# A recommender tower on one core: ten tables looked up by matmul instead of eight, and the first layer of one tile placed between quarters of the next tile's Gram products

**Trace summary.** One profiled execution on the slowest core, in us unless ns is written; L12 is line 12 of the kernel. 1 busy time (PEld: TensorE's weight loads), 2 busy tenths in 40 slices (PEclk: granted clock), 3 DMA queues, 4 the chain that ended last, 5 costly groups with the idle time before them and its releaser, 6 DMA issues.

```text
span 127.7 us, 3365 instructions
## 1 busy us (share of the span) xinstructions
PE 95.5 (75%) x1474; PEld 79.6 (62%) x1474; DVE 52.4 (41%) x104; ACT 50.9 (40%) x83; POOL 81.8 (64%) x79
## 2 busy tenths in 40 slices
PE   6959291799979998693199699348586994677992
PEld 3536280677847886482199597357466984567891
DVE  1389938407999692233401044401030152014211
ACT  4375894548829931036311063122016112403120
POOL 2288977978888897878777878777778787000000
PEclk9999999769999999999657999995555599689999
DMA  1999987382097995212121212121212121000000
GB/s 52 258 277 283 248 237 217 80 246 62 21 266 217 224 282 167 67 46 62 41 59 49 65 48 62 41 51 51 64 49 60 42 67 41 21 5 5 0 0 0
DMA packets 6686, 13.20 MB, mean 103 GB/s; under 512 B 1863, under 2 KB 2889, under 8 KB 6672
## 3 DMA queue, kind: packets, MB, share of 16 engines
q1 hardware_dynamic: 4224, 8.01, 23.2%
q0 software_dynamic: 2304, 4.72, 13.8%
q10 hardware_dynamic: 144, 0.26, 0.8%
HBM read 12.98 MB, written 0.00 MB: 102 GB/s over the span
## 4 chain that ended last, share of the span: by engine, by line
POOL 53%; PE 18%; issue 18%; DMA 8%; POOLq 1%; DVE 1%
POOL rows L270 53%; PE h_full_ps L402 6%; PE gram_ps L356 5%; DMA rows<-in_tbl,ids_sb 4%; DMA ids_sb<-in_ids_gathered 4%; PE h_ps L323 2%; PE last_bank_ps L323 1%; PE last_bank_ps L311 1%; POOLq L74 1%; PE h_ps L333 1%; PE pairs_ps L311 1%; PE h_full_ps L343 1%; DVE h_t L569 0%; PE pairs_ps L382 0%; DVE y L575 0%
## 5 line engine op out<-in xcount | busy, mean ns | idle before, releaser
L270 POOL DMA_INDIRECT rows<-in_tbl,ids_sb x72 | 81.1, 1126 | 25.8 <-issue 21.3
L549 DVE TENSOR_SCALAR one_hot<-lookup_ids,row_number 125x512 fp32r<-125x512 int32 x52 | 21.6, 487 | 7.5 <-PE h_full_ps L294 3.8
L356 PE MATMUL gram_ps<-feats 128*32 128x27 f32 x1024 | 14.8, 209 | 6.3 <-issue 5.1
L290 PE MATMUL h_full_ps<-one_hot,table_high 125*128 125x512 f32 x64 | 18.5, 413 | 0.0
L356 PEld LDWEIGHTS gram_ps<-feats 128*32 128x32 f32 x1024 | 12.8, 125 | 8.8 <-issue 7.8
L294 PE MATMUL h_full_ps<-one_hot,table_low 125*128 125x512 f32 x64 | 18.1, 407 | 0.0
L198 ACT COPY feats<-pairs_ps 128x512 f32<-128x512 f32 x8 | 8.4, 1047 | 23.5 <-PE pairs_ps L311 23.5
L402 PE MATMUL h_full_ps<-pairs_t,w_pairs_sb 117*128 117x128 f32 x96 | 15.3, 321 | 0.0
L294 PEld LDWEIGHTS h_full_ps<-one_hot,table_low 125*128 125x128 f32 x64 | 12.9, 201 | 3.0
L402 PEld LDWEIGHTS h_full_ps<-pairs_t,w_pairs_sb 117*128 117x128 f32 x96 | 14.5, 236 | 0.2 <-issue 0.2
L290 PEld LDWEIGHTS h_full_ps<-one_hot,table_high 125*128 125x128 f32 x64 | 11.9, 193 | 2.3
(11 more groups left out here) (44 smaller groups left out, 87.9 us busy)
## 6 DMA issues: line engine op xcount, KB each, us to landing
table<-in_tbl SPq DMA_DIRECT2D x8, 448.0 KB
lookup_ids<-in_ids_looked_up SPq DMA_DIRECT2D x7, 256.0 KB, 4.5
rows<-in_tbl,ids_sb POOLq DMA_INDIRECT x72, 2.7
w_pairs_sb<-in_w_pairs SPq DMA_DIRECT2D x1, 702.0 KB
w_sb<-in_W_top SPq DMA_DIRECT2D x1, 512.0 KB
w_dense_sb<-in_w_dense SPq DMA_DIRECT2D x1, 512.0 KB
table<-in_tbl SPq DMA_DIRECT2D x8, 52.0 KB
lookup_ids<-in_ids_looked_up ACTq DMA_DIRECT2D x1, 256.0 KB, 4.4
```

What stands on the lines that cost most here:

```text
L270: nc.gpsimd.indirect_dma_start(out=rows[place][:, slot, :], out_offset=None, in_=gathered_tables[slot], in_offset=bass.IndirectOffsetOnAxi ...
L290: nc.tensor.matmul(lookup_ps[j % 2], table_high[j % SPLIT_BUFFERS][:, c * DIM:(c + 1) * DIM], one_hot[j % 2][c][:, :], start=(c == 0), sto ...
L356: last = nc.tensor.matmul(gram_ps[SLOTS * s:SLOTS * (s + 1), i, 0:FEATS], feats[:, i, s, :], feats[:, i, s, 0:FEATS], start=True, stop=Tru ...
L549: nc.vector.tensor_scalar(one_hot[j % 2][c][:, :], lookup_ids[0:LOOKUP_PARTS, j, :], row_number[0:LOOKUP_PARTS, c:c + 1], None, ALU.is_equ ...
```

**Timings so far.**

| | us |
|---|---|
| median of 3 runs | 129.16 (128.73 to 130.38) |
| the profiled execution's own time | 129.51 |
| span of the profiled execution | 127.7 |
| TensorE busy in matmuls | 95.5 (75%) |
| VectorE busy | 52.4 (41%) |
| ScalarE busy | 50.9 (40%) |
| GpSimd busy | 81.8 (64%) |
| share of GpSimd's gathers in the chain that ended last | 53% |

**Computes.**

```python
e = jnp.stack([tbl_0[ids[:, 0]], ..., tbl_25[ids[:, 25]]], axis=1)   # 512 x 26 x 128
sd = jnp.einsum('bfd,bd->bf', e, dense)                              # 26 products with the dense vector
ss = jnp.einsum('bfd,bgd->bfg', e, e)
pairs = ss[:, iu, ju]                                                # 325 pairs
h = jnp.concatenate([dense, sd, pairs, dense], axis=1)               # 512 x 607
h = jnp.maximum(h @ W_top1 + b_top1, 0.0)                            # 512
h = jnp.maximum(h @ W_top2 + b_top2, 0.0)                            # 256
y = h @ W_top3                                                       # 1
```

**Modification.** Ten tables are looked up, the two new ones with 1250 rows in ten chunks of 125 rows, and 16 are gathered: 64 gathers and four banks for a tile, all banks of four. Each tile has a row buffer of its own. TensorE's order in the tiles is written out: the first layer of tile 0 stands between the quarters of the Gram products of tile 1, that of tile 1 between those of tile 2, and the transposes of the following tile's banks come right behind. The first layer of tile 2 still stands ahead of the Gram products of tile 3. Both halves of the second layer now have a PSUM bank each.

```diff
-LOOKUPS = 8
+LOOKUPS = 10
+LOOKED_UP = sorted(range(FIELDS), key=lambda f: TABLE_ROWS[f])[:LOOKUPS]
+CHUNKS_OF = [TABLE_ROWS[f] // LOOKUP_PARTS for f in LOOKED_UP]
-DVE_CHUNKS = [7 if j % 2 else 6 for j in range(LOOKUPS)]
+DVE_CHUNKS = [chunks - (1 if j % 2 else 2) for j, chunks in enumerate(CHUNKS_OF)]
+BANKS_AFTER = {1: 0, 2: 1, 4: 2, 6: 3}
...
-        rows = [sb(f"rows{place}", [128, GATHERS, DIM]) for place in range(PLACES)]
+        rows = [sb(f"rows{t}", [128, GATHERS, DIM]) for t in range(TILES)]
...
             for t in range(TILES):
                 for bank in range(ROW_BANKS):
-                    if t >= PLACES:
-                        pool.wait_ge(bank_transposed, (t - 1) * ROW_BANKS + bank + 1)
...
+            def gram_beside_first_layer(t):
+                features_in_place(t)
+                gram(t, 0)
+                first_layer_of_dense(t - 1, 0)
+                gram(t, 1)
+                first_layer_of_pairs(t - 1, 0, range(PAIR_TILES))
+                gram(t, 2)
+                first_layer_of_dense(t - 1, 1)
+                gram(t, 3)
+                first_layer_of_pairs(t - 1, 1, range(PAIR_TILES))
...
             for j in range(LOOKUPS):
                 look_up(j)
+                if j in BANKS_AFTER:
+                    transpose_bank(0, BANKS_AFTER[j])
+            features_in_place(0)
+            for part in range(GRAM_PARTS):
+                gram(0, part)
+            for bank in range(ROW_BANKS):
+                transpose_bank(1, bank)
+            turn_pairs(0)
+
+            gram_beside_first_layer(1)
+            for bank in range(ROW_BANKS):
+                transpose_bank(2, bank)
+            second_layer(0)
+            turn_pairs(1)
+            score(0)
+
+            gram_beside_first_layer(2)
+            for bank in range(EARLY_BANKS):
+                transpose_bank(3, bank)
+            second_layer(1)
+            turn_pairs(2)
+            score(1)
+            first_layer_of_dense(2, 0)
+            transpose_bank(3, 2)
+            first_layer_of_pairs(2, 0, range(PAIR_TILES))
+            first_layer_of_dense(2, 1)
+            first_layer_of_pairs(2, 1, range(PAIR_TILES - 1))
+            transpose_bank(3, 3)
+            first_layer_of_pairs(2, 1, range(PAIR_TILES - 1, PAIR_TILES))
+
+            features_in_place(3)
+            for part in range(GRAM_PARTS):
+                gram(3, part)
+            second_layer(2)
...
```

More of the change, by code:

```diff
@@ L9 @@
               1000, 1000, 1250, 1000, 1000, 12500, 1000, 12500, 12500, 1250, 12500, 1250, 1250]
-LOOKUPS = 8
-LOOKED_UP = [f for f in range(FIELDS) if TABLE_ROWS[f] == min(TABLE_ROWS)][:LOOKUPS]
+LOOKUPS = 10
+LOOKED_UP = sorted(range(FIELDS), key=lambda f: TABLE_ROWS[f])[:LOOKUPS]
 GATHERED = [f for f in range(FIELDS) if f not in LOOKED_UP]
 GATHERS = len(GATHERED)
-LOOKUP_CHUNKS = 8
-LOOKUP_PARTS = min(TABLE_ROWS) // LOOKUP_CHUNKS
-DVE_CHUNKS = [7 if j % 2 else 6 for j in range(LOOKUPS)]
-ACT_CHUNKS = [LOOKUP_CHUNKS - chunks for chunks in DVE_CHUNKS]
+LOOKUP_PARTS = 125
+CHUNKS_OF = [TABLE_ROWS[f] // LOOKUP_PARTS for f in LOOKED_UP]
+LOOKUP_CHUNKS = max(CHUNKS_OF)
+CHUNK_COUNTS = sorted(set(CHUNKS_OF))
+CHUNKS_IN_ALL = sum(CHUNK_COUNTS)
+FIRST_ROW_NUMBER = [sum(CHUNK_COUNTS[:CHUNK_COUNTS.index(chunks)]) for chunks in CHUNKS_OF]
+DVE_CHUNKS = [chunks - (1 if j % 2 else 2) for j, chunks in enumerate(CHUNKS_OF)]
+ACT_CHUNKS = [CHUNKS_OF[j] - chunks for j, chunks in enumerate(DVE_CHUNKS)]
 DVE_CHUNKS_BEFORE = [sum(DVE_CHUNKS[:j]) for j in range(LOOKUPS)]
@@ L38 @@
 EARLY_BANKS = 2
-LATE_BANKS = 3
-PLACES = 3
+GRAM_PARTS = 4
+assert GATHERS == ROW_BANKS * PER_BANK
 TABLE_BUFFERS = 2
@@ L116, in dlrm_tower @@
         ident = sb("ident", [128, 128])
[L118 to L119 removed]
+        h2_ps = pb("h2_ps", [128, 2, 512])
         gram_ps = pb("gram_ps", [128, GROUPS, SLOTS])
@@ L134, in dlrm_tower @@
         lookup_ps = [h1_full_ps[:, c, :] for c in range(2)]
-        second_ps = [h2_ps[:, 0:TILE], last_bank_ps[:, PER_BANK - 1, :]]
-        score_ps = h2_ps[0:1, TILE:2 * TILE]
+        second_ps = [h2_ps[:, c, 0:TILE] for c in range(J2)]
+        score_ps = h2_ps[0:1, 0, TILE:2 * TILE]
         ids_loaded = sem("ids_loaded")
@@ L158, in dlrm_tower @@
         dense_copied = sem("dense_copied")
-        gathered = [[sem(f"gathered{place}_{bank}") for bank in range(ROW_BANKS)] for place in range(PLACES)]
+        gathered = [[sem(f"gathered{t}_{bank}") for bank in range(ROW_BANKS)] for t in range(TILES)]
         bank_transposed = sem("bank_transposed")
@@ L218, in load_table @@
             def load_table(j):
-                rows_first = 112 * LOOKUP_CHUNKS
-                sp.dma_start(table[j % TABLE_BUFFERS][0:112, :],
-                             lookup_tables[j][0:rows_first, :].rearrange("(p c) d -> p (c d)", c=LOOKUP_CHUNKS)
+                chunks = CHUNKS_OF[j]
+                rows_first = 112 * chunks
+                sp.dma_start(table[j % TABLE_BUFFERS][0:112, 0:chunks * DIM],
+                             lookup_tables[j][0:rows_first, :].rearrange("(p c) d -> p (c d)", c=chunks)
                              ).then_inc(table_loaded[j % TABLE_BUFFERS], 16)
-                sp.dma_start(table[j % TABLE_BUFFERS][112:LOOKUP_PARTS, :],
-                             lookup_tables[j][rows_first:, :].rearrange("(p c) d -> p (c d)", c=LOOKUP_CHUNKS)
+                sp.dma_start(table[j % TABLE_BUFFERS][112:LOOKUP_PARTS, 0:chunks * DIM],
+                             lookup_tables[j][rows_first:, :].rearrange("(p c) d -> p (c d)", c=chunks)
                              ).then_inc(table_loaded[j % TABLE_BUFFERS], 16)
@@ L249, in _ @@
         def _(pool):
-            nc.gpsimd.iota(row_number_i[:, :], pattern=[[1, LOOKUP_CHUNKS]], base=0,
-                           channel_multiplier=LOOKUP_CHUNKS).then_inc(row_number_i_set, 1)
+            for n, chunks in enumerate(CHUNK_COUNTS):
+                first = sum(CHUNK_COUNTS[:n])
+                nc.gpsimd.iota(row_number_i[:, first:first + chunks], pattern=[[1, chunks]], base=0,
+                               channel_multiplier=chunks).then_inc(row_number_i_set, 1)
             nc.gpsimd.memset(ones[:, :], 1.0).then_inc(ones_set, 1)
@@ L270, in _ @@
                         nc.gpsimd.indirect_dma_start(
-                            out=rows[place][:, slot, :], out_offset=None, in_=gathered_tables[slot],
+                            out=rows[t][:, slot, :], out_offset=None, in_=gathered_tables[slot],
                             in_offset=bass.IndirectOffsetOnAxis(ap=ids_sb[:, ids_column:ids_column + 1], axis=0),
-                        ).then_inc(gathered[place][bank], 16)
+                        ).then_inc(gathered[t][bank], 16)
         @block.tensor
@@ L281, in look_up @@
                     pe.wait_ge(lookup_copied, j - 1)
-                for chunks in (range(DVE_CHUNKS[j]), range(DVE_CHUNKS[j], LOOKUP_CHUNKS)):
+                for chunks in (range(DVE_CHUNKS[j]), range(DVE_CHUNKS[j], CHUNKS_OF[j])):
                     pe.wait_ge(table_high_split, j + 1)
@@ L295, in look_up, with transpose_bank @@
                                                 table_low[j % SPLIT_BUFFERS][:, c * DIM:(c + 1) * DIM],
-                                                one_hot[j % 2][c][:, :], start=False, stop=(c == LOOKUP_CHUNKS - 1))
+                                                one_hot[j % 2][c][:, :], start=False, stop=(c == CHUNKS_OF[j] - 1))
                 last.then_inc(looked_up, 1)
-            def transpose_bank(t, place, bank):
-                if place == 0 and bank == 2:
+            def transpose_bank(t, bank):
+                if t == 0 and bank == 2:
                     pe.wait_ge(dense_copied, 1)
-                if bank in (2, 3) and place > 0:
+                if bank in (2, 3) and t > 0:
                     pe.wait_ge(gram_turned, t * 2)
-                tiles_here = t - (PLACES - 2) if place == PLACES - 1 else 1
-                pe.wait_ge(gathered[place][bank], tiles_here * (16 * len(slots_of(bank))))
+                pe.wait_ge(gathered[t][bank], 16 * len(slots_of(bank)))
                 for slot in slots_of(bank):
-                    last = nc.tensor.transpose(bank_ps[bank][:, slot % PER_BANK, :], rows[place][:, slot, :],
+                    last = nc.tensor.transpose(bank_ps[bank][:, slot % PER_BANK, :], rows[t][:, slot, :],
                                                ident[:, :])
@@ L341, in first_layer_of_dense @@
                 pe.wait_ge(w_dense_summed, 1)
+                if t > 0:
+                    pe.wait_ge(act_h1_rectified, t)
+                    pe.wait_ge(dve_h1_rectified, t)
+                else:
+                    pe.wait_ge(lookup_copied, LOOKUPS)
                 for j in range(half * H1, (half + 1) * H1):
@@ L345, in first_layer_of_dense, with first_layer_of_pairs, features_in_place @@
                                      skip_group_check=True)
-            def interact_and_classify(t, led, followed):
```

(133 more changed lines are left out.)

33 lines of the change are left out of this document (15 added, 18 removed).

**Effect.** Change in run time: -3.5%.

| | before | after |
|---|---|---|
| median, us | 129.49 (128.73 to 130.38, 4 runs) | 125.34 (124.28 to 126.38, 4 runs) |
| the profiled execution's own time, us | 129.51 | 126.38 |
| its span, us | 127.7 | 124.6 |
| TensorE busy in matmuls, us | 95.5 | 101.2 |
| VectorE busy, us | 52.4 | 63.1 |

The ratio is 0.965, with a 95% interval of 0.954 to 0.976: faster by 3.5%. The profiled execution after is the slowest of its four, so its span is about 1 us longer than that of a typical one.

A forecast was written before the change was run, and what follows sets the result against it. The prediction took GpSimd's gathers to bound the kernel behind the look-ups. It summed 129.2 - 10 (eight gathers) + 2.5 (slower gathers) + 1 (late path) + 0.5 (fuller last bank) = 123 us, range 118.5 to 127 us.

The forecast's parts named there:

- Gathers set the path, 1.25 us each: Behind the look-ups GpSimd's gathers bound the kernel; eight fewer at 1.25 us each bring the last landing 10 us earlier.
- The two more look-ups cost gathers: Look-ups, paced by VectorE, end near 61.5 us instead of 50; slower gathers beside them cost 2 to 3 us.
- The two paths nearly meet, +1 us: At tile 3's last rows, TensorE, at 13 us a tile, arrives about when gathers land; 1 us added for lateness.
- The tail, 17.6 + 0.5 = 18.1 us: Tile 3 alone, last landing to span's end: stays 17.6 us, plus 0.5 us for a full last bank.
- The strongest way to the other side: TensorE's path from the look-ups sets the end: 61.5 + 70.4 us span, about 133 us; slower by over 2%: 0.07.

**Why the prediction was right, and where it was not.**

The main cause: the end of this kernel is set by GpSimd's gathers, one after the other, and the change leaves out eight of 72. Six gathers put back alone, with everything else of the change kept, took the kernel from 125.34 to 132.94 us, 1.27 us each (1.1 us by the ratios to the kernel before, which was measured beside both), and so past the 129.49 us of the kernel before. Faster gathers show the same from the other side: with most of VectorE's instructions beside them cut short the last one started 8.6 us earlier, and the time, of one execution, fell by 8.1 us.

*Gathers set the path, 1.25 us each: right.* The prediction took 10 us off for eight gathers. The six added ones confirm the price to some tenths of a us. The interleaving, by contrast, carries nothing: with the old order of the tiles on all engines the kernel took 124.99 us (ratio to before 0.9655, interval 0.956 to 0.975, against 0.965). TensorE in the changed kernel only reaches the wait for tile 2's rows sooner and stands there for 2.85 and 5.15 us. Filling that wait with the second layer gave 125.06 us by the median (122.57 to 125.60), as tile 3's rows then made TensorE wait for 1.24 us; a gain of 1 to 2 us is not excluded. The row buffer that each tile got cannot have paid either: in the trace of the kernel before, where tile 3's rows went to tile 2's buffer, GpSimd never stood longer than the usual 0.30 us between two gathers. The second layer's own PSUM banks were not tried alone.

*The two more look-ups cost gathers: right in kind, mis-sized and in part for the wrong reason.* This is the step that failed: "Eleven more such microseconds hold back some two gathers, 2 to 3 us." It assumed that the look-ups grow from 50 to 61.5 us and that the gathers keep their pace of the old look-ups for that long. Neither happened. The look-ups ended at 51.4 us. For one thing, the two long tables cost VectorE 9.5 us (38.83 to 48.36 us in the changed kernel's timeline) and not 11.3, since its one-hots overlap: eight of them took 3.24 us, not eight times 0.487. For another, the bank transposes had moved behind later look-ups, and TensorE no longer waited for rows in front of them, as it had in the kernel before for 7.4 us in all (TensorE's timeline there):

```profile
15.19 0.66 PE L311 MATMUL pairs_ps<-ident,rows 128*128 128x128 f32 x4 [2.64 <-DMA rows<-in_tbl,ids_sb]
...
23.12 0.66 PE L311 MATMUL pairs_ps<-ident,rows 128*128 128x128 f32 x4 [3.60 <-DMA rows<-in_tbl,ids_sb]
...
38.60 0.44 PE L311 MATMUL last_bank_ps<-ident,rows 128*128 128x128 f32 x2 [1.18 <-DMA rows<-in_tbl,ids_sb]
```

VectorE's work was thus pressed into the same time: between 15 and 50 us it was busy for 34.29 us instead of 23.39, and GpSimd did 16 gathers instead of 22. The last gather came 5.26 us earlier and not 7 to 8, so the cost was 10 - 5.26 = 4.7 us where 2.5 stood in the sum. With the transposes alone put back to where they stood before, one behind each of the first four look-ups, the look-ups ended at 59.0 us and the last gather came 7.3 us earlier than in the kernel before: there the assumption held, and the cost, in one trace, was 2.7 us. So the step had the two tables about right, and what it left out is the new placement of the transposes, which packs the look-ups and slows the gathers.

That VectorE is what slows the gathers is shown by two runs of one execution each. With most of its one-hot instructions narrowed from 512 to 8 columns, the pitch of the gathers during the look-ups, from one start to the next, fell from 2.18 to 1.49 us and the time to 117.25 us, although as many bytes moved and TensorE and ScalarE did the same work. With 3.7 MB of table loads left out and every engine's work kept, the pitch stayed at 2.07 us and the time at 125.23 us. It can be read in the trace of the changed kernel too. VectorE's timeline has trains of 7 and 8 one-hots, and GpSimd's has gathers that end with them:

```profile
34.91 2.85 DVE L577 TENSOR_SCALAR one_hot<-lookup_ids,row_number 125x512 fp32r<-125x512 int32 x7
37.69 1.21 DVE L584 TENSOR_TENSOR table_low<-table,table_high 125x1024 fp32r<-125x1024 f32 x1
38.83 3.24 DVE L577 TENSOR_SCALAR one_hot<-lookup_ids,row_number 125x512 fp32r<-125x512 int32 x8
```

```profile
34.58 3.31 POOL L277 DMA_INDIRECT rows<-in_tbl,ids_sb  x1 [0.30 <-issue]
38.19 4.00 POOL L277 DMA_INDIRECT rows<-in_tbl,ids_sb  x1 [0.30 <-issue]
```

The first gather ends at 37.89 us, 0.13 us behind a train's end at 37.76; the second at 42.19 us, 0.12 us behind the end at 42.07. The Trainium skill, SBUF — State Buffer, section "SBUF: two separate sides", says that GpSimd cannot write the descriptors of its own transfers while VectorE runs an instruction in a two-port mode. The traces of this case agree as to VectorE's effect; which port it is, they do not show.

*Placement in the look-ups: no part in the sum.* With the transposes put back the look-ups ended at 59.0 us and the kernel took 124.47 us, no longer than the changed one: the 7.6 us of shorter look-ups bought nothing. TensorE spent them waiting for tile 2's rows, 8.0 us in all against 0.6 us with the transposes put back.

*The two paths nearly meet, +1 us: near enough.* The prediction gave TensorE 13 us a tile and let it come to tile 3's last rows just as they land. At tile 3's last bank TensorE was at 105.26 us; the last gather, started at 102.22 us and landed 2.5 to 2.7 us later as its like do, was there at about 104.8. TensorE is late by some 0.5 us. The predicted landing was 102.5 us. In the order that the prediction had in mind, look-ups to 59.0 us, the rows were there at 102.7 us and TensorE, after three tiles in 43 us, still waited 0.77 us for them.

*The tail, 17.6 + 0.5 = 18.1 us, a little short.* From the landing to the end of the span it took 18.1 us with six more gathers (113.38 to 131.5) and 18.35 us in the old order. In the changed kernel's profiled execution it took 19.3 us from TensorE's arrival; 1.6 us of that is the second layer of tile 2, 3.68 instead of 2.05 us at half the granted clock, as the section on the hardware shows. Over the changed kernel and its six variants, one trace each, the tail was 17.7 to 19.8 us, in the mean 18.9.

The strongest way to the other side was that TensorE's path, begun 11.3 us later and at 17.6 us a tile, would give 133 us. It fell twice: the path began only 1.4 us later, and when it began 7.6 us later still the time stayed. The sum said 123 us and the kernel took 125.34: the 2.2 us too little for the look-ups are as large as the difference. The rest cancels, which is luck: the late path was put at 1 us and was 0.5, the tail was too short by 0.8 us in the mean, and the sum started from 129.2 us where the kernel before took 129.49 us beside the changed one. The forecast was right in its way and its cause; the size was off by the step above.

**What to carry to other kernels.**

When one engine's queue of equal pieces sets the end, count the pieces, and price what replaces them also by what it takes from that queue: here eight gathers of 1.25 us gave 10 us back, and the VectorE work that replaced two tables took 4.7 us of it through slower gathers. Reordering the engine that waits for that queue moved the waits here, not the end. And shortening a stage beside the queue can make the queue slower, if the same work of the disturbing engine gets packed more densely: here look-ups shorter by 7.6 us went with a last gather 2.1 us later.

**What the runs showed of the hardware.**

A gather whose GpSimd instruction takes 0.94 us alone took up to 4.00 us beside VectorE's train of eight one-hots, and the two longest ended 0.12 and 0.13 us after a train. By that they were held over several VectorE instructions in a row, not over one of about 0.4 us. But others, at 28.68 and 30.18 us, took only 1.19 and 1.23 us with VectorE busy throughout; what lets one gather through in a train and not another stays open. Beside a single table split it is plainer. With the one-hots narrowed, the five gathers that began 0.16 to 0.43 us after the start of a split took 1.63 to 2.12 us, and each ended 0.81 or 0.82 us behind the split's end; those that began just before a split or 0.01 us after its start (12.84, 20.04, 35.16 and 23.78 us) took 0.94 or 0.95 us.

Less dense VectorE work costs less: with the waits back in the look-ups the last gather started at 100.14 us, with VectorE's instructions unchanged. The changed kernel and its three variants that kept both the 64 gathers and the denser VectorE work had it at 101.35 to 102.79 us, so the difference is 1.2 to 2.7 us, from one trace each.

TensorE's granted clock fell behind its pauses. Windows of the changed kernel, then the same stretch in the kernel with the old tile order:

```profile
108.70:111.50 2.80, 0.78 (x80) 0.77 (x79) 0.00 (x0) 0.00 (x0) 0.00 (x0) 1.00 0.00 0
111.50:115.00 3.50, 3.50 (x26) 3.48 (x17) 1.47 (x3) 1.37 (x3) 0.00 (x0) 0.51 0.02 5
```

```profile
109.00:111.00 2.00, 0.26 (x30) 0.14 (x20) 0.00 (x0) 0.00 (x0) 0.00 (x0) 1.00 0.00 0
111.00:115.00 4.00, 4.00 (x109) 3.82 (x105) 2.11 (x5) 1.65 (x4) 0.00 (x0) 1.00 0.02 4
```

Both kernels pause inside the last Gram products for 2.06 and 1.74 us; in the first the clock then stood at 0.51, the lower level of 1.2 GHz, and the 16 matmuls of the second layer took 3.68 us, in the second it stayed at full speed and they took 2.05 us. The Trainium skill, TensorE: Matmul & The Clock Gate, section "Part 1: The HAM clock gate", describes a clock that follows TensorE's activity; that much agrees. In the second kernel the clock had stood at 0.61 of full speed from 105 to 109 us and had just risen. Each of the eight traces has such a pause: behind those of 1.50, 1.67, 1.74 and 1.96 us the second layer took 2.05 us, behind those of 2.04, 2.06, 2.38 and 2.62 us it took 3.14, 3.68, 3.67 and 3.12 us. The longer pauses are the ones that cost, but their length alone does not settle it: in the changed kernel four transposes behind an idle time of 2.85 us took 0.63 us, as at full speed, and the next four, behind 5.15 us, took 1.09 us. What decides between two pauses as close as 1.96 and 2.04 us, these runs do not tell.
